# GpSimd multiplies two states at a time in a Mamba block's scan

### Which function is being tuned?

```python
def _selective_scan(u, dt, A, Bm, Cm, D):
    dA = jnp.exp(dt[..., None] * A)
    dBu = (dt * u)[..., None] * Bm[:, :, None, :]
    ...
    _, h = jax.lax.associative_scan(combine, (dA, dBu), axis=1)   # h = dA * h_before + dBu, along the sequence
    y = jnp.einsum('blds,bls->bld', h, Cm)
    return y + u * D

def _mamba(x, ...):
    xin, z = jnp.split(jnp.einsum('bld,ed->ble', x, in_proj_w), 2, axis=-1)
    xc = jax.nn.silu(_causal_depthwise_conv(xin, conv_w, conv_b))
    dt, Bm, Cm = jnp.split(jnp.einsum('bld,ed->ble', xc, x_proj_w), [DT_RANK, DT_RANK + D_STATE], axis=-1)
    dt = jax.nn.softplus(jnp.einsum('blr,dr->bld', dt, dt_proj_w) + dt_proj_b)
    y = _selective_scan(xc, dt, -jnp.exp(A_log), Bm, Cm, D)
    return jnp.einsum('bld,ed->ble', y * jax.nn.silu(z), out_proj_w)

x = x + _layernorm(h + _mamba(_layernorm(h, ln_gamma, ln_beta)))   # h = _layernorm(x)
...                                                    # then a channel mix with two gates, of the same width
```

### What was edited?

GpSimd multiplies `h` by C for two states (t-1 and t, at odd t) in one operation of 128x2048, except for the last two states of a unit, which stay single. TensorE adds both products of a pair in the step of the second. GpSimd's `dbu` products are made for pairs of states too: 0 and 1, 6 and 7, and in even units 8 and 9 (unit 0 without 0 and 1), in place of the single states 0, 3, 6, 8, 12. The rings of `h` and `dbu` have six buffers in place of five, the ring of rows five in place of four; `first_hT`, `scaled` and `mixed` share buffers with others. The steps in which VectorE makes its `dbu` are placed anew. At the end, state 253 is multiplied in a pair with 252, and only 254 is still multiplied in halves by GpSimd.

```diff
--- before.py
+++ after.py
@@ -24,14 +24,15 @@
 LAG = 3
 DBU_AHEAD = 2
 SPREAD = 2
-FIRST_MADE_AT = {0: 0, 1: 1, 2: 2, 4: 3, 5: 4, 7: 5, 9: 5, 13: 9, 23: 19, 27: 24}
+FIRST_MADE_AT = {0: 0, 1: 1, 2: 2, 3: 2, 4: 3, 5: 4, 10: 7, 11: 8, 12: 9, 13: 9, 27: 24}
 KEEP_BUSY = {2: 5, 3: 2}
 POOL_AHEAD = 4
-POOL_STATES = (0, 3, 6, 8, 12)
-H_RING = 5
-DBU_RING = 5
+POOL_PAIRS = (0, 6, 8)
+MADE_AHEAD = {8: 3, 11: 3, 15: 1, 5: 3, 10: 3, 12: 1}
+H_RING = 6
+DBU_RING = 6
 PROD_RING = 4
-BC_RING = 4
+BC_RING = 5
 PER_GROUP = 2
 X_RING = 6
 STAT_RING = 6
@@ -124,17 +125,31 @@
 
 
 def pool_makes_at(t):
-    at = lambda made: made - (2 if made < S // 4 else POOL_AHEAD)
-    return [made for made in range(max(t, 0), t + POOL_AHEAD + 1) if at(made) == t and made < STEPS and by_pool(made)]
+    made = t + POOL_AHEAD
+    return [made] if 0 <= made < STEPS and made % 2 == 0 and by_pool(made) else []
 
 
 def dve_makes_at(t):
-    at = lambda made: FIRST_MADE_AT.get(made, made - DBU_AHEAD)
+    at = lambda made: FIRST_MADE_AT.get(made, made - MADE_AHEAD.get(made % S, DBU_AHEAD))
     return [made for made in range(max(t, 0), t + 2 * DBU_AHEAD + 1) if at(made) == t and made < STEPS and not by_pool(made)]
 
 
 def by_pool(t):
-    return t > 0 and t % S in POOL_STATES and (t // S % 2 == 0 or t % S != POOL_STATES[1])
+    u, s = t // S, t % S
+    return t > 1 and s - s % 2 in POOL_PAIRS and (s - s % 2 != POOL_PAIRS[-1] or u % 2 == 0)
+
+
+def products_at(t):
+
+    if t % S >= S - 2:
+        return t, 1
+    return (t - 1, 2) if t % 2 == 1 else None
+
+
+def sums_at(t):
+    last = t - LAG
+    made = products_at(last) if 0 <= last < STEPS else None
+    return range(made[0], made[0] + made[1]) if made else ()
 
 
 def pool_made(t):
@@ -202,7 +217,6 @@
         xr = sb("xr", [P, X_RING, TILES, P])
         hn = sb("hn", [P, TILES, P])
         hT = sb("hT", [P, L])
-        first_hT = sb("first_hT", [P, L])
         xz = sb("xz", [P, XZ_RING, 2, HALVES, L])
         low = sb("low", [P, L])
         dt = sb("dt", [P, 2, HALVES, L])
@@ -217,10 +231,12 @@
         f = sb("f", [P, TILES, P])
         fT = sb("fT", [P, L + 1])
         key = sb("key", [P, L])
+
+        first_hT = key
         gates = sb("gates", [P, 2, TILES, P])
-        scaled = sb("scaled", [P, L])
-        mixed = sb("mixed", [P, L])
         o = sb("o", [P, 2, TILES, P])
+
+        scaled, mixed = hT, hn[:].rearrange("p j d -> p (j d)")
 
 
         bn = sb("bn", [P, 8, 6])
@@ -317,8 +333,12 @@
                 return y_acc[:, t].unsqueeze(1).to_broadcast([P, HALVES, L])
             return bc[:, t // PER_GROUP % BC_RING, 0, t % PER_GROUP].unsqueeze(1).to_broadcast([P, HALVES, L])
 
-        def c_row(t):
-            return bc[:, t // PER_GROUP % BC_RING, 1, t % PER_GROUP].unsqueeze(1).to_broadcast([P, HALVES, L])
+        def rows(kind, first, count):
+            at = first % PER_GROUP
+            return bc[:, first // PER_GROUP % BC_RING, kind, at:at + count].unsqueeze(2).to_broadcast([P, count, HALVES, L])
+
+        def ring_of(buffer, ring, first, count):
+            return buffer[:, first % ring:first % ring + count]
 
         block = ctx.enter_context(nc.Block())
 
@@ -411,12 +431,14 @@
                                         ALU.mult).then_inc(shift_made, 1)
 
             for t in range(FIRST, STEPS):
-                if 0 <= t < STEPS - 3:
+                made = products_at(t) if 0 <= t < STEPS - 2 else None
+                if made is not None:
+                    first, count = made
                     pool.wait_ge(scanned, 2 * t + 2)
                     bc_ready(pool, t)
                     wait(pool, y_added, t + 1 - PROD_RING)
-                    nc.gpsimd.tensor_tensor(prod[:, t % PROD_RING], h[:, t % H_RING], c_row(t),
-                                            ALU.mult).then_inc(prod_made, 1)
+                    nc.gpsimd.tensor_tensor(ring_of(prod, PROD_RING, first, count), ring_of(h, H_RING, first, count),
+                                            rows(1, first, count), ALU.mult).then_inc(prod_made, count)
                 p = unit_at("shift", t)
                 if p is not None:
                     shift_of(p)
@@ -425,9 +447,9 @@
                 for made in pool_makes_at(t):
                     bc_ready(pool, made)
                     pool.wait_ge(dtu_made, made // S + 1)
-                    wait(pool, scanned, 2 * (made + 1 - DBU_RING))
-                    nc.gpsimd.tensor_tensor(dbu[:, made % DBU_RING], dtu[:], b_row(made),
-                                            ALU.mult).then_inc(dbu_pool, 1)
+                    wait(pool, scanned, 2 * (made + 2 - DBU_RING))
+                    nc.gpsimd.tensor_tensor(ring_of(dbu, DBU_RING, made, 2), dtu[:].unsqueeze(1).to_broadcast([P, 2, HALVES, L]),
+                                            rows(0, made, 2), ALU.mult).then_inc(dbu_pool, 2)
                 u = unit_at("dtu", t)
                 if u is not None and u > 0:
                     dt_ready(pool, u)
@@ -449,7 +471,7 @@
                                             ALU.add).then_inc(out_made, 1)
 
 
-            for t in (STEPS - 3, STEPS - 2):
+            for t in (STEPS - 2,):
                 bc_ready(pool, t)
                 pool.wait_ge(y_added, t + 1 - PROD_RING)
                 for half in range(HALVES):
@@ -1079,11 +1101,11 @@
                     for half in range(HALVES):
                         nc.tensor.matmul(y_acc[:, half], diag_d[:, half], xz[:, u % XZ_RING, 0, half],
                                          start=True, stop=False)
-                if t < STEPS - 3:
+                if t < STEPS - 2:
                     pe.wait_ge(prod_made, t + 1)
                 for half in range(HALVES):
-                    if t >= STEPS - 3:
-                        pe.wait_ge(pool_last_prod, 2 * (t - STEPS + 3) + half + 1)
+                    if t == STEPS - 2:
+                        pe.wait_ge(pool_last_prod, half + 1)
                     last = nc.tensor.matmul(y_acc[:, half], ident[:], prod[:, t % PROD_RING, half],
                                             start=False, stop=(s == S - 1 or (t, half) == (STEPS - 2, 0)))
                     if (t, half) == (STEPS - 2, 0):
@@ -1206,13 +1228,15 @@
 
             for t in range(FIRST, STEPS):
                 side_work(t, 0)
-                if 0 <= t - LAG < STEPS:
-                    add_states(t - LAG)
+                for added in sums_at(t):
+                    add_states(added)
                 side_work(t, 1)
 
 
-            for t in range(STEPS - LAG, STEPS - 1):
-                add_states(t)
+            for t in range(STEPS - LAG, STEPS):
+                for added in sums_at(t + LAG):
+                    if added < STEPS - 1:
+                        add_states(added)
             t = STEPS - 1
             pe.wait_ge(dve_last_prod, 1)
             nc.tensor.matmul(y_acc[:, 1], ident[:], prod[:, t % PROD_RING, 1], start=False, stop=True).then_inc(last_y, 1)
```

### What did one profiled run look like?

One profiled execution on the slowest core, in us unless ns is written; L12 is line 12 of the kernel. 1 busy time (PEld: TensorE's weight loads), 2 busy tenths in 40 slices (PEclk: granted clock), 3 DMA queues, 4 the chain that ended last, 5 costly groups with the idle time before them and its releaser, 6 DMA issues.

```text
span 894.5 us, 9262 instructions
## 1 busy us (share of the span) xinstructions
PE 827.9 (93%) x2462; PEld 398.2 (45%) x2462; DVE 875.2 (98%) x925; ACT 720.6 (81%) x1233; POOL 842.9 (94%) x411
## 2 busy tenths in 40 slices
PE   8989989999999999999999999999999999988996
PEld 5434434453444535344353444435344353433543
DVE  6999999999999999999999999999999999999997
ACT  5887878878888888888788788887888788877776
POOL 2998999999999999999999999999999999999994
PEclk9999999999999999999999999999999999999999
DMA  4645444454454454454454544455454444554521
GB/s 130 221 156 188 144 160 169 156 201 144 155 194 155 166 174 162 163 191 163 140 195 157 201 156 153 156 184 163 172 166 162 155 172 154 172 172 150 180 70 36
DMA packets 55797, 144.39 MB, mean 161 GB/s; under 512 B 5146, under 2 KB 22594, under 8 KB 55746
## 3 DMA queue, kind: packets, MB, share of 16 engines
q1 hardware_dynamic: 54098, 143.78, 47.8%
q10 hardware_dynamic: 1648, 0.03, 0.1%
HBM read 138.55 MB, written 5.24 MB: 161 GB/s over the span
## 4 chain that ended last, share of the span: by engine, by line
DVE 41%; issue 25%; POOL 16%; ACT 12%; PE 3%; DMA 2%; DVEq 0%; POOLq 0%; ACTq 0%; SPq 0%
DVE h L911 26%; POOL prod L418 11%; DVE dbu L804 9%; ACT da L721 3%; POOL dbu L429 3%; ACT hn L528 2%; POOL dtu L437 2%; ACT L544 2%; ACT dt L497 2%; DVE bn L794 1%; DVE yg L815 1%; DMA bc<-bc_scratch 1%; ACT L548 1%; PE y_acc L1087 1%; ACT dtu_ps L574 1%
## 5 line engine op out<-in xcount | busy, mean ns | idle before, releaser
L418 POOL TENSOR_TENSOR prod<-h,bc 128x1024 f32<-128x1024 f32 x253 | 593.8, 2374 | 32.1 <-DVE h L911 31.8
L911 DVE TENSOR_TENSOR_SCAN h<-da,dbu 128x512 f32<-128x512 f32 x512 | 594.3, 1206 | 7.2 <-ACT da L721 5.8
L1087 PE MATMUL y_acc<-prod,ident 128*128 128x512 f32 x1020 | 480.1, 600 | 29.3 <-POOL prod L418 29.0
L721 ACT ACTIVATE da<-dt,neg_a 128x512 f32<-128x512 f32 x512 | 348.3, 686 | 142.6 <-DVE h L911 140.9
L1087 PEld LDWEIGHTS y_acc<-prod,ident 128*128 128x128 f32 x1020 | 184.8, 190 | 263.3 <-issue 180.8
L804 DVE TENSOR_TENSOR dbu<-dtu_ps,bc 128x1024 f32<-128x1024 f32 x183 | 219.9, 1203 | 0.2 <-DMA bc<-bc_scratch 0.2
L429 POOL TENSOR_TENSOR dbu<-dtu,bc 128x1024 f32<-128x1024 f32 x71 | 168.4, 2372 | 0.0
L1173 PE MATMUL misc<-hT,tap_wT 128*128 128x512 f32 (+1 forms) x240 | 115.9, 597 | 4.6 <-ACT hT L497 2.7
L1173 PEld LDWEIGHTS misc<-hT,tap_wT 128*128 128x128 f32 x240 | 44.4, 190 | 65.7 <-issue 49.3
L1126 PE MATMUL misc<-xz,xp_wT 128*128 128x512 f32 x60 | 29.6, 616 | 15.9 <-ACT gates L677 14.6
L437 POOL TENSOR_TENSOR dtu<-dt,xz 128x1024 f32<-128x1024 f32 x15 | 35.6, 2371 | 0.0
(11 more groups left out here) (192 smaller groups left out, 749.8 us busy)
## 6 DMA issues: line engine op xcount, KB each, us to landing
bc<-bc_scratch SPq DMA_DIRECT2D x127, 1024.0 KB, 5.2
xr<-in_L_attn_x SPq DMA_DIRECT2D x16, 256.0 KB, 2.9
out<-o SPq DMA_DIRECT2D x15, 256.0 KB, 5.0
bc_scratch<-low SPq DMA_DIRECT2D x16, 64.0 KB, 4.9
bc<-bc_scratch SPq DMA_DIRECT2D x1, 512.0 KB, 4.3
h<-in_L_attn_in_proj_w SPq DMA_DIRECT2D x2, 128.0 KB, 3.6
out<-v SPq DMA_DIRECT2D x2, 128.0 KB, 1.8
out_w<-in_L_attn_out_proj_w SPq DMA_DIRECT2D x1, 128.0 KB, 4.0
```

What stands on the lines that cost most here:

```text
L418: nc.gpsimd.tensor_tensor(prod[:, t % PROD_RING], h[:, t % H_RING], c_row(t), ALU.mult).then_inc(prod_made, 1)
L721: nc.scalar.activation(da[:, half], dt[:, u % 2, half], ACT.Exp, scale=neg_a[:, half, s:s + 1]).then_inc(da_made, 1)
L911: nc.vector.tensor_tensor_scan(h[:, t % H_RING, half], da[:, half], dbu[:, t % DBU_RING, half], 0.0, ALU.mult, ALU.add).then_inc(scanned, 1)
L1087: last = nc.tensor.matmul(y_acc[:, half], ident[:], prod[:, t % PROD_RING, half], start=False, stop=(s == S - 1 or (t, half) == (STEPS - 2 ...
```

### How fast was the old version?

| | before |
|---|---|
| median of 3 runs | 896.88 us (896.71 to 897.47) |
| the profiled execution's own time | 896.4 us |
| its span | 894.5 us |
| VectorE (DVE) busy | 875.2 us, 98% |
| GpSimd (POOL) busy | 842.9 us, 94% |
| TensorE (PE) busy | 827.9 us, 93% |
| ScalarE (ACT) busy | 720.6 us, 81% |
| granted TensorE clock, mean | 0.997 |

### What happened to the run time?

Slower: a run takes 8.4% more time than it did.

The changed kernel takes 972.75 us (971.16 to 974.23, four runs) against 896.8 us (896.68 to 897.47): a ratio of 1.084, 95% interval 1.0827 to 1.0853. It is 76 us slower.

The account below looks back on a forecast made before the run. VectorE was taken to bound the steady part, with GpSimd close behind. 896.9 less 8.4 for VectorE products, plus 1.5 for waits and 1.0 at the end, gave 891.0 us, range 885.5 to 898.5.

Parts of the forecast that it names:

- VectorE bounds; both engines' work must fall: Steady part: VectorE busy 164.38 of 165 us, GpSimd close behind at 162.59 and 161.99, so both must work less.
- Seven VectorE products go, 8.4 us: Steady part: GpSimd makes 78 B products, not 71; seven VectorE products of 1203 ns go, gaining 8.4 us if nothing else binds.
- A pair takes 4.53 us; GpSimd's work falls by 16 us: GpSimd: 2048 elements take 4.53 us, 0.22 under two of 1024; its work falls about 16 us, staying just under VectorE.
- I allow 1.5 us for waits of VectorE: Rings: longer ones must cover pairs' later start and C pairs behind B pairs, 9 us together; VectorE waits 1.5 us.
- About 1 us at the end: Kernel's end: halves of state 254 end about 2.3 us later; VectorE works until 873.9, so about 1 us is lost.
- The rival on the other side: GpSimd: joining saves nothing, seven more products make it the bound at 166 us per 165; about 902 us; slower 0.18.

### Why was the prediction wrong?

**The main cause.** GpSimd's products of h and C come too late for TensorE when two states are multiplied together. On average they end 8.1 us after the scan of their state, where they ended 4.6 us after it. TensorE's program has the sums in fixed steps, with the fills that ScalarE evacuates behind them, and ScalarE's program has the next `da` behind those evacuations. So a late product can stop VectorE, which isn't its direct reader, by way of two engines. In one such stall a pair's product of 4.53 us and 3.70 us of its sums ran first; ScalarE had then waited 2.77 us for the next fill, and VectorE waited 1.86 us for `da`. VectorE's idle time ahead of its scans until `da` rose from 5.8 to 79.8 us, and the span by 74.9. With the products of h and C (the C products) single and all the rest of the change kept, the kernel took 922.9 us in place of 972.75: 50 of the 76 us. With the C pairs in the rings of the change and the products of dt, u and B (the B products) as before, it took 1000.8 us.

**VectorE's idle time is this wait.** In eight of the eleven kernels the span of the profiled execution, less VectorE's wait for `da`, lies between 884 and 890 us:

| kernel | span, us | wait for da, us | difference, us |
|---|---|---|---|
| before | 894.5 | 5.8 | 888.7 |
| everything single, new assignment and placement | 915.0 | 30.3 | 884.7 |
| B pairs only | 920.4 | 35.8 | 884.6 |
| B pairs, C pair as two operations, each after its own scan | 940.4 | 54.5 | 885.9 |
| the same, both after the second scan | 946.2 | 58.9 | 887.3 |
| the changed kernel | 969.4 | 79.8 | 889.6 |
| the changed kernel, first sum of a unit ahead of the output projection | 969.6 | 82.6 | 887.0 |
| the changed kernel, sums state by state | 992.6 | 103.5 | 889.1 |
| six product buffers, four of rows | 969.7 | 65.0 | 904.7 |
| six product buffers, four of rows, later sums | 959.6 | 46.8 | 912.8 |
| C pairs only, B products as before | 1000.6 | 98.0 | 902.6 |

The two kernels with four buffers of rows also wait 17.0 and 24.3 us for rows; less these too they come to 887.7 and 888.5. In the last one VectorE is busy for 883.5 us in place of 873.9, with seven B products more. The table says which wait VectorE's idle time consists of. It doesn't by itself say what makes `da` late.

**How the 76 us build up.** Down the same rows by the measured medians: 896.8 before; 917.0 with the new assignment, placement and rings and every operation single (+20); 922.9 with B pairs (+6); 943.9 with the C products at the pair's place and added in pairs (+21); 948.4 with the first of the two waiting for the second scan (+4.5, hardly beyond the spread); 972.75 joined (+24). The steps hold in this order alone, as the parts aren't additive. In the same order a product ended on average (units 3 to 14) 4.6, 5.4, 5.5, 6.0, 6.8 and 8.1 us after its scan, and its sum 8.7, 9.7, 9.7, 12.7, 12.8 and 13.5. So the step of 24 us goes with later products, and the step of 21 us mostly with later sums. The joined operation costs not by its work, which is 0.2 us less, but by its grain: neither state is handed on before 4.53 us are over.

**"VectorE bounds; both engines' work must fall."** The reading of the profile was right, and it wasn't enough. VectorE was full at 164.38 of 165 us, and in the changed kernel it is busy for 149.54 of 165. That an engine is full says how much it works, and not what must arrive in time to keep it so.

**"Seven VectorE products go, 8.4 us."** They did go, 183 to 176 of about 1.2 us. The durations of all VectorE's operations add up to 8.8 us less. Its busy time fell by only 1.3 us, since an operation that follows a wait no longer overlaps with the one before: the overlaps fell from 72.8 to 65.2 us. No run shows the 8.4 us as a gain; the loss is nine times as large.

**"A pair takes 4.53 us; GpSimd's work falls by 16 us."** The duration was right (4531 ns). The saving was taken too large: two single operations back to back overlap, one starting 2.31 us after the other though each shows 2.37, so that GpSimd's busy time fell by 4.5 us, from 842.9 to 838.4. That didn't make GpSimd the bound of the changed kernel, where it is busy 86% against 94% before.

**"I allow 1.5 us for waits of VectorE."** This is the step that failed. It asked whether the rings of `h` and `dbu` would hold VectorE up directly, and that answer was right: VectorE has no wait for GpSimd of note after the change. It didn't ask who else reads a product. TensorE does, three steps after the scan, and behind its sums stand the fills, ScalarE's evacuations and `da`. VectorE's wait at the end of that path grew by 74 us where 1.5 were allowed.

TensorE's waits for products, read alone, would not have told this. Its weight loads waited 79.8 us for products before the change, without harm to VectorE, and 82.0 after; its matmuls sat idle for them for 29.0 and 43.2 us. With each C pair as two operations the matmuls waited only 12.2 us for products, and the kernel was still 47 us slower than before. What grew is what stands behind the sums.

That the path runs through the sums is borne out in part by moving them: with most sums one or two steps later, against a kernel with the same rings, the matmuls' idle time for products fell from 38.8 to 15.1 us and VectorE's wait for `da` from 65.0 to 46.8. The time fell by 13 us, as VectorE then waited 7 us more for rows.

**"About 1 us at the end."** It was 2.2 us: from the last scan to the end 22.0 us before and 24.3 after. TensorE could start the sums of the last pair only at 944.21, ran without a gap from there, and VectorE, done with its products at 947.61, waited for it for 1.20 us. The forecast looked at GpSimd's products and VectorE's, and not at the sums between.

**The rival on the other side** (joining saves nothing, GpSimd becomes the bound, 902 us) had the sign and not the reason for this kernel: GpSimd is idle for more of the time than before (busy 149.90 of 165 us, where it was 162.59). Without any pair and with the seven more B products it may be part of the reason, as said under what stays open.

**Explanations that fell.** TensorE idles 3.4 us per unit ahead of the output projection in the changed kernel, since the first sum of a unit moved behind it. With that sum put back ahead of it, the time moved by 3 us, to 969.6. GpSimd waits 54 us for free product buffers; with six buffers in place of four that wait fell to 4 us and the time was 971.5 us (one run). This leaves room for a gain of up to some 17 us, as the ring of rows was made shorter in the same run and VectorE then waited 17.0 us for rows.

**What stays open.** The 20 us with every operation single come from the assignment of 78 B products, VectorE's new steps or the rings and shared buffers. These weren't separated. GpSimd is busy for 858.4 us there, 15.5 more than before the change, and in a stretch of 165 us it is as full as it was before (162.44), while VectorE is no longer full (157.98). So GpSimd's added work is the nearest candidate, and no run tests it. The trace also shows ScalarE waiting 22.5 us there for GpSimd's `shift`, which it didn't before, and 24 us for TensorE's z and convolution fills.

The 21 us of the C products at the pair's place weren't split between GpSimd's order and TensorE's. TensorE's 40.7 us of idle time ahead of the output projection stand in that kernel too, and they were removed only in the kernel with joined pairs. Nor is it shown why the B pairs and the new placement take back 28 us of the 104 that the C pairs cost with the old B products.

TensorE's clock is a rival that no run separates. The mean granted clock fell from 0.997 to 0.970, and with the same 2462 matmuls TensorE's busy time rose from 827.9 to 852.6 us. TensorE now has 43% of the chain that ended last, so the lower clock may be part of the loss. I estimate from the busy time that it takes 25 of the 76 us directly at most.

### What carries over to other kernels?

Before joining two operations of an engine, ask when the first result is wanted, and by whom, and what stands behind that reader in its program; a busy share says nothing of it. Here products that arrived 3.5 us later came with 74 us more of waiting on the full engine, through two others. The reader's own waits are a poor warning: they grew by 2 us at the weight loads and 14 at the matmuls. Follow instead what its program does next, and who waits for that. In this kernel, with three of four engines over 90% busy and all walking in step, handing on each state as it was done was worth more (24 us in all) than the 0.2 us that joining saves per pair.

### What did the runs show of the hardware?

Two VectorE products of 128x512 with both inputs in SBUF took 693 and 685 ns at the end of the kernel before, when GpSimd was idle but for the first and the last 0.1 us. After the change they meet GpSimd's operations (timeline of the kernel after):

```profile
944.11 2.95 POOL L479 TENSOR_TENSOR prod<-h,bc 128x512 f32<-128x512 f32 x2
...
945.23 2.38 DVE L947 TENSOR_TENSOR prod<-h,bc 128x512 f32<-128x512 f32 x2
```

The first VectorE product took 697 ns. GpSimd's second began within it, at 945.34, and took 1.72 us where the one before took 1.27. VectorE's second began within that, at 945.85, took 1.76 us and ended 0.55 us after GpSimd's. It looks like each waiting for the other's end, not like both slowing. By SBUF — State Buffer of the Trainium skill, section "SBUF: two separate sides", VectorE with two SBUF inputs and GpSimd share a port pair as an exclusive lock for a whole instruction; by that, the trace agrees. Through the body of the kernel VectorE's scans and `dbu` products have one input in PSUM, and they took 1206 and 1201 to 1203 ns in both kernels beside an almost always busy GpSimd.

In the changed kernel, after 3.43 us of waiting ahead of the output projection, TensorE came back at half its clock (stretches by engine: length, busy time, granted clock, DMA share, GB/s):

```profile
555.90:559.36 3.46, 0.03 (x2) 0.95 0.73 264
559.36:561.40 2.04, 2.04 (x3) 0.50 0.13 32
561.40:563.80 2.40, 2.40 (x18) 0.79 0.00 0
563.80:568.00 4.20, 4.20 (x11) 1.00 0.67 249
```

A granted clock of 0.50 is the lower of its two levels, 1.2 GHz. The first two matmuls behind that wait, and their like in the other units, took 1017 ns on average against 592 in the kernel whose C products were single, which has no such wait. In the kernel with the first sum of a unit ahead of the output projection this wait is gone and these matmuls take 592 ns again. But the mean granted clock stayed at 0.968, and the sums of products took 623 ns on average where they took 603. So that the time moved by only 3 us there doesn't tell what the clock costs.
